# Issuing the down weights' load and the residual's store from ScalarE instead of the sync engine

**Profiler page.** One profiled execution on the slowest core, in us unless ns is written; L12 is line 12 of the kernel. 1 busy time (PEld: TensorE's weight loads), 2 busy tenths in 40 slices (PEclk: granted clock), 3 DMA queues, 4 the chain that ended last, 5 costly groups with the idle time before them and its releaser, 6 DMA issues.

```text
span 899.5 us, 18954 instructions
## 1 busy us (share of the span) xinstructions
PE 794.9 (88%) x5456; PEld 654.2 (73%) x5457; DVE 609.0 (68%) x1619; ACT 516.4 (57%) x1373; POOL 357.4 (40%) x399
## 2 busy tenths in 40 slices
PE   2657999999999999999999999996798699999994
PEld 1346667767777767777766767764798699999993
DVE  0367786787787787787787788774366466666663
ACT  1324776676576576577477477471565355555551
POOL 6751322325324324424423423423154555555554
PEclk9978999999999999999999999999799899999997
DMA  5536000401400400400400401249878788888882
GB/s 150 127 69 223 4 1 1 167 2 36 166 0 35 166 0 35 166 0 35 166 0 35 166 0 36 106 175 373 272 166 269 189 218 213 225 217 225 218 221 40
DMA packets 46996, 110.58 MB, mean 123 GB/s; under 512 B 6577, under 2 KB 34066, under 8 KB 39442
## 3 DMA queue, kind: packets, MB, share of 16 engines
q0 software_dynamic: 17248, 51.38, 21.2%
q1 hardware_dynamic: 29714, 58.79, 20.4%
HBM read 74.27 MB, written 36.05 MB: 123 GB/s over the span
## 4 chain that ended last, share of the span: by engine, by line
PE 58%; DVE 13%; issue 10%; ACT 7%; POOL 6%; DMA 4%; DVEq 0%; POOLq 0%; SPq 0%; ACTq 0%
PE bank L868 11%; PE bank L698 8%; PE sbank L678 8%; PE sbank L881 6%; PE bank L666 6%; PE bank L706 5%; PE bank L657 4%; ACT pr L987 4%; PE bank L689 4%; POOL g L448 4%; DVE pr L1426 3%; PE sbank L882 3%; DVE nmax L1412 3%; DVE kT L1245 2%; PE bank L856 1%
## 5 line engine op out<-in xcount | busy, mean ns | idle before, releaser
L498 POOL TENSOR_SCALAR pr<-pr,rinv 128x384 f32<-128x384 f32 x96 | 124.4, 1307 | 304.4 <-DVE rinv L1416 290.8
L987 ACT ACTIVATE pr<-sbank,nmax 128x384 f32<-128x384 f32 x288 | 165.4, 586 | 68.8 <-DVE nmax L1412 68.6
L527 POOL DMA_INDIRECT out<-yv,dst x62 | 99.2, 1600 | 116.9 <-DVE yv L1595 85.3
L1412 DVE TENSOR_REDUCE nmax<-sbank 128x2 f32<-128x768 f32 x144 | 133.4, 953 | 16.9 <-PE sbank L678 11.9
L1099 ACT ACTIVATE hg<-bank,bi_t 128x256 f32<-128x256 f32 x186 | 77.8, 476 | 93.9 <-PE bank L868 93.9
L689 PE MATMUL bank<-ident,pr 128*128 128x128 f32 x864 | 112.5, 276 | 18.7 <-DVE kT L1245 18.0
L868 PE MATMUL bank<-xT,wu 128*128 128x256 f32 x930 | 118.1, 286 | 7.7 <-DMA wu<-up_parts 6.8
L868 PEld LDWEIGHTS bank<-xT,wu 128*128 128x128 f32 x930 | 112.6, 194 | 12.5 <-issue 10.0
L689 PEld LDWEIGHTS bank<-ident,pr 128*128 128x128 f32 x864 | 96.2, 140 | 32.4 <-DVE kT L1245 28.8
L1579 DVE TENSOR_TENSOR hT<-hg,hT 128x512 fp32r<-128x512 f32 x93 | 61.4, 690 | 76.8 <-ACT hT L1104 76.8
L666 PE MATMUL bank<-xb,wq 128*128 128x384 f32 x480 | 110.8, 362 | 1.6 <-DVE xb L1229 1.3
(11 more groups left out here) (208 smaller groups left out, 1150.4 us busy)
## 6 DMA issues: line engine op xcount, KB each, us to landing
wu<-up_parts POOLq DMA_DIRECT2D x32, 1152.0 KB, 6.9
up_parts<-up SPq DMA_DIRECT2D x8, 1152.0 KB, 4.2
down_parts<-down SPq DMA_DIRECT2D x8, 1152.0 KB, 6.6
wd<-down_parts SPq DMA_DIRECT2D x1, 9216.0 KB, 27.1
xr<-routed_rows SPq DMA_DIRECT2D x32, 258.0 KB, 3.0
down<-in_WoT SPq DMA_DIRECT2D x8, 576.0 KB, 5.5
up<-in_WiT SPq DMA_DIRECT2D x8, 384.0 KB, 3.5
raw_last<-in_WiT SPq DMA_DIRECT2D x16, 192.0 KB, 3.9
```

Source lines behind the costliest of these rows:

```text
L498: pool.tensor_scalar(pr[p % 2][:, hd, 0, :], pr[p % 2][:, hd, 0, :], rinv[:, p % 2, 0, hd:hd + 1], None, ALU.mult).then_inc(p_norm, 1)
L987: act.activation(pr[p % 2][:, hd, m, :], sbank[:, half + hd, 0:SEQ], ACT.Exp, bias=nmax[:, p % 2, m, hd:hd + 1], accum_out=rsum[:, p % 2, ...
L1412: dve.tensor_reduce(nmax[:, p % 2, m, :], sbank[:, half:half + 2, 0:SEQ], AX_X, ALU.max, negate=True).then_inc(s_max, 1)
```

**Timings so far.**

| what | before |
|---|---|
| median of 3 runs | 901.4 us (899.72 to 902.83) |
| profiled execution | 901.2 us, its span 899.5 us |
| TensorE busy | 794.9 us, 88% |
| VectorE, ScalarE, GpSimd busy | 68%, 57%, 40% |
| mean TensorE clock granted | 0.974 |
| DMA | 110.58 MB, mean 123 GB/s |

**Reference program.**

```python
h = tokenizer(x)                                  # image patches, three levels
h = concatenate([h, txt], axis=1)                 # 8 batches x 384 tokens x 192
h = h + attention(layernorm(h))                   # 12 heads of 64
# routed feed-forward: 8 experts, the best 2 of each token
xf = layernorm(h); vals, idx = top_k(xf @ Wr.T, 2); w = softmax(vals)
hid = gelu(xf @ Wi[e].T + bi[e])                  # 192 -> 768
h = h + sum_k w[:, k] * (hid @ Wo[idx_k].T + bo[idx_k])
```

**Change tried.** ScalarE issues two transfers that SyncE issued. The load of wd comes behind the exponential of the routing gap (gap_exp, L998) in the fifth step of the last attention batch, with the same two waits. The store of h comes behind the first two blocks' high-part copies (block_high), with the same wait on h_done. SyncE's program has neither, and is otherwise the same.

```diff
@@ SyncE
-            sp.wait_ge(w_done, 1)
-            sp.wait_ge(s_parts, 32 * E)
-            sp.dma_start(wd[:].bitcast(F32).rearrange("p (e f) d -> p e (f d)", e=E), down_parts.rearrange("e p c -> p e c")).then_inc(s_down, 16)
...
             for u in range(2):
                 load_rows(u, u)
-            sp.wait_ge(h_done, B * MT)
-            sp.dma_start(out[0:NTOK, :].rearrange("(t p) d -> p t d", p=P), h[:]).then_inc(h_out, 16)
             for n in range(FIRST - 2):
                 load_next(n, n % 2)
@@ ScalarE, batch(), p == 4
                         if route and not more:
                             gap_exp(b - 1)
                             seen.passed()
+                            act.wait_ge(w_done, 1)
+                            act.wait_ge(s_parts, 32 * E)
+                            act.dma_start(wd[:].bitcast(F32).rearrange("p (e f) d -> p e (f d)", e=E), down_parts.rearrange("e p c -> p e c")).then_inc(s_down, 16)
@@ ScalarE, start of the blocks
             block_high(0, 0)
             block_high(1, 1)
+            act.wait_ge(h_done, B * MT)
+            act.dma_start(out[0:NTOK, :].rearrange("(t p) d -> p t d", p=P), h[:]).then_inc(h_out, 16)
             block_gelu(0, 0)
```

**Predicted.** Transfers, not an engine, were taken to bound the kernel where the change acts. About 4 us more for scatters and 3 to 4 us for rows, about 7 us, gave 908.4 us against 901.4 us, range 902.5 to 914.

**After the run.** The kernel now needs 1.2% more time.

The changed kernel takes 911.55 us in the median of 3 runs (910.07 to 913.27) against 901.4 us: a ratio of 1.0117, 95% interval 1.0096 to 1.0138, so it is about 10 us slower. The profiled execution's span grew from 899.5 to 909.9 us. TensorE's busy time hardly moved (794.9 to 796.6 us): what was added is waiting.

The account below looks back on a forecast made before the run.

Parts of the forecast that it names:

- Transfers bound this stage, and TensorE is fed from there to the end, so the end moves by as much as the first block's start: From last scatter through first row load (5.70, 8.33 us) to the hidden layer at 637.43 us: start's shift moves the end equally.
- The issue is 11.5 us later and the load ends between 635 and 642 us: Down weights' load, behind ScalarE's gap exponential: issued at 607.95 instead of 596.45 us, ending about 635, or near 642 us.
- Its own lateness: Down weights' late landing: should stay covered, as they are needed only some 9 us after the hidden layer starts.
- 4 us more for the scatters and 3 to 4 us more for the rows, about 7 us: Last scatters and first block's row load, beside the late load: 4 us and 3 to 4 us longer, about 7 us.
- a sign that the load's end had freed them: Scatters landing at 623.95 us, just after the load's end at 623.55 us: the load's end would otherwise free them.
- The 2.73 us that the prediction set beside this: GpSimd's wait at a scatter beside nothing large, taken to show that scatters pay for company.
- The store's later start gives the rows a little room and has slack behind: Residual's store, starting after the first rows: leaves them a little room; first result's scatter keeps several us of slack.
- The way to the other side: Scatters land as before, first rows without the store take half of 8.33 us: about 897 us; chance of faster 0.14.

**Why the prediction was right.**

**The main cause** of the 10 us is the hour at which the down weights' load is issued, not the engine or the queue that issues it. ScalarE reaches its issue only at 607.50 us, SyncE was free to issue at 596.45 us, and between 596 and 608 us the transfers fell from 353 to 1 GB/s. The load then ended at 642.1 instead of 623.55 us, the first block's rows took 15.17 instead of 8.33 us to land beside it, and TensorE began the first block 8.31 us later. Moved early again but still issued by ScalarE, with the store there too, the kernel took 902.75 us. Held back to the same hour in SyncE's own queue, with nothing moved to ScalarE, it took 912.01 us, against 911.55 us for the change. The load moved to ScalarE alone took 910.77 us, the store alone 902.37 us.

**"Transfers bound this stage, and TensorE is fed from there to the end, so the end moves by as much as the first block's start"**: right in the main. The first block's transposes began 8.31 us later (633.60 to 641.91 us), and none of that was given back. But the way from there to the end was not untouched: it took 268.0 instead of 265.9 us in the profiled executions, so the end moved by 2 us more than the start.

**"The issue is 11.5 us later and the load ends between 635 and 642 us"**: right, at the upper end. The issue came 11.05 us later, at 607.50 us, and the load ended at 642.1 us. Its own lateness stayed covered, as forecast; TensorE first used it at 654.88 us.

**"4 us more for the scatters and 3 to 4 us more for the rows, about 7 us"**: the mechanism was right and the sum near (8.35 us), the division was not, and the sum came near because one term was too large and the other too small. That part was luck. The scatters' landing grew by 1.51 us (5.70 to 7.21 us), the row load by 6.84 us (8.33 to 15.17 us). The prediction took the landing of the scatters at 623.95 us, just after the load's end at 623.55 us, for a sign that the load's end had freed them; in the changed kernel they landed at 625.43 us with the load still 17 us from its end. In the kernel before, too, the load was under way when the last scatter was issued at 618.25 us, so the scatters paid for its company already and had little more to lose. The 2.73 us that the prediction set beside this are GpSimd's wait alone; counted as the 5.70 us are, from the start of the last scatter's instruction (559.52 us) to GpSimd's going on (563.36 us), they are 3.84 us. The rows paid more: issued at 626.50 us, they landed within half a microsecond of the load. With only half of the load issued late, and ended at 622.4 us, before the rows were issued, they landed in 7.54 us. So what they paid for is a load not yet served; how the price grows with what is left of it was not measured.

**"The store's later start gives the rows a little room and has slack behind"**: half right. With the store alone moved, the rows landed in 7.35 instead of 8.33 us, but the way from the first block's start to the third block's hidden layer grew from 16.74 to 18.19 us, 0.55 us of it in the hidden layer at a lower granted clock and 0.9 us up to the landing of the third block's up weights. In the changed kernel this way grew by 1.02 us to 17.76 us; with the load moved alone it was 16.40 us. The measured 911.55 us lies 3 us above the forecast of 908.4 us, inside its range of 902.5 to 914. The profiled executions show three places for that, together a little more than it: 1.3 us in front (8.31 against 7 us), 1.0 us on this way, and 1.4 us in a later wait for up weights (6.79 instead of 5.35 us), which no experiment places. That the store's move cost anything in all is not shown: the medians of the change and of the load moved alone, 911.55 and 910.77 us, lie closer together than either kernel's own runs.

**The way to the other side**, rows freed of the store landing in half their time: it did not come. Where only the store was moved, its absence was worth 1 us (7.35 against 8.33 us); in the change the load took its place beside the rows.

The Trainium skill, page "DMA: Bandwidth & Descriptors", section "Issuing engines are not separate DMA queues", says that transfers of all issuing engines end on the same 16 DMA engines and interleave there. This case's traces agree: at the late hour the row load took 15.17 us in a queue apart from the load (the change) and 15.21 us behind it in the same queue (the kernel before with its load held back).

**What to carry to other kernels.**

A transfer's place in a program decides when it is issued: here ScalarE, busy with the attention, issued the load 11 us later than SyncE, which was free to, and the free stretch of transfer time that was lost that way was not found again. Before moving a large load, look for what small transfer the chain will wait for while it is in flight; here a 258 KB row load paid for 9.4 MB that were issued 11 us later. Giving the load another queue made no measurable difference here, and splitting it took off only some 3 to 4 of the 10 us: what was left of it met later work, in one run ScalarE's own program and in the other the next row load.

**What the runs showed of the hardware that was not expected.**

ScalarE's issue of a transfer took 0.39 to 0.44 us in all these kernels, but 5.31 us where a 4.7 MB load was issued 0.46 us after the 2.4 MB store in the same queue; the same load issued after the store had landed took 0.39 us. Why the issue stood still was not tested.

A small transfer did not always overtake the large one that was under way. The 258 KB row load, 3.0 us in the median in the kernel before, took 14.77, 15.17 and 15.21 us in the three kernels that issued the whole load late, and each time it landed within 1 us of the load's landing (641.16 and 641.9, 641.67 and 642.1, 643.26 and 642.5 us). In two of the three it had a queue of its own. Other transfers did overtake: in the changed kernel the scatters landed at 625.43 us and the first block's up weights, 1.2 MB issued 3 us ahead of the rows, at 634.9 us, with the load's end at 642.1 us. And with half of the load moved to 649.10 us, a row load issued 3 us behind it landed at 664.52 us, 4.8 us before that half. What decides this was not tested.
